# Edge loop of a four-layer graph network: the second layer's bias and the low attribute product on one half of the partitions each, next to each other on TensorE

## What was changed

The two rows of the bias move to partitions 64 and 96, and the bias product reads only partitions 64 to 127. The low attribute product reads only partitions 0 to 63, and so no longer adds the product of the two low parts. The order on TensorE changes: both high attribute products, then the bias of the second layer, then both low attribute products. The wait for `mishB` moves with the bias, ahead of the low attribute products.

```diff
-        b2_raw = mask[0:33, 1, :]
+        b2_raw = mask[:, 1, :]
+        beside = slice(DE, P)
+        B2_HI, B2_LO = (slice(at, at + 1) for at in (DE, DE + 32))
...
-            def first_layer(n, q, quad, g, g_use):
+            def first_layer(n, q, quad, g, g_use, bias=None):
...
                 for c in range(2):
                     f = slice((2 * p + c) * P, (2 * p + c + 1) * P)
-                    to = bank[p][:, 2 * c * P:2 * (c + 1) * P]
-                    eng.matmul(to, w1c_hi[:, f], eaT[:, k, :], start=False, stop=False, skip_group_check=True)
-                    mm = eng.matmul(to, w1c_lo[:, f], eaT[:, k, :], start=False, stop=True, skip_group_check=True)
+                    eng.matmul(bank[p][:, 2 * c * P:2 * (c + 1) * P], w1c_hi[:, f], eaT[:, k, :], start=False, stop=False,
+                               skip_group_check=True)
+                if bias is not None:
+                    second_bias(*bias)
+                for c in range(2):
+                    f = slice((2 * p + c) * P, (2 * p + c + 1) * P)
+                    mm = eng.matmul(bank[p][:, 2 * c * P:2 * (c + 1) * P], w1c_lo[0:DE, f], eaT[0:DE, k, :], start=False,
+                                    stop=True, skip_group_check=True)
                 mm.then_inc(s["preA"], 1)
 
-            def second_layer(n, q, scattering=True):
+            def second_bias(n, q, scattering):
+
+                need(eng, s["mishB"], n - 1)
+                mm = eng.matmul(bank[2 + q % 2][:, :], ones_r[beside, :], b2_rows[beside, :], start=True, stop=False,
+                                skip_group_check=True)
+                if scattering:
+                    mm.then_inc(s["scattered"], 1)
+
+            def second_layer(n, q):
...
-                need(eng, s["mishB"], n - 1)
                 to = bank[2 + p][:, :]
-                mm = eng.matmul(to, ones_r[:, :], b2_rows[:, :], start=True, stop=False)
-                if scattering:
-                    mm.then_inc(s["scattered"], 1)
...
                 if first:
-                    first_layer(n, q, quad, g, g_use)
+                    first_layer(n, q, quad, g, g_use, (n - 3, (q - 3) % 4, scatters) if second else None)
+                elif second:
+                    second_bias(n - 3, (q - 3) % 4, scatters)
                 if second:
-                    second_layer(n - 3, (q - 3) % 4, scattering=scatters)
+                    second_layer(n - 3, (q - 3) % 4)
```

More of the change, by code:

```diff
@@ L386, in _ @@
                 eng.dma_start(w1c_raw[half * DE:(half + 1) * DE, :], ins["L1_gnn_W1"][2 * D:2 * D + DE, :]).then_inc(s["w1c_in"], 16)
-                eng.dma_start(b2_raw[32 * half:32 * half + 1, :], ins["L1_gnn_b2"].rearrange("(a d) -> a d", a=1)).then_inc(s["b2_in"], 16)
+                eng.dma_start(b2_raw[(B2_HI, B2_LO)[half], :], ins["L1_gnn_b2"].rearrange("(a d) -> a d", a=1)).then_inc(s["b2_in"], 16)
             for c in range(FT):
@@ L990, in second_layer @@
                     eng.wait_ge(s["loA"], n + 2)
-                need(eng, s["mishB"], n - 1)
                 to = bank[2 + p][:, :]
-                mm = eng.matmul(to, ones_r[:, :], b2_rows[:, :], start=True, stop=False)
-                if scattering:
-                    mm.then_inc(s["scattered"], 1)
                 for c in range(NT):
                     hi, lo = h_hi[:, k, c, p * P:(p + 1) * P], h_lo[:, k, c, p * P:(p + 1) * P]
-                    eng.matmul(to, hi, w2_hi[:, c, :], start=False, stop=False)
-                    eng.matmul(to, hi, w2_lo[:, c, :], start=False, stop=False)
-                    mm = eng.matmul(to, lo, w2_hi[:, c, :], start=False, stop=(c == NT - 1))
+                    eng.matmul(to, hi, w2_hi[:, c, :], start=False, stop=False, skip_group_check=True)
+                    eng.matmul(to, hi, w2_lo[:, c, :], start=False, stop=False, skip_group_check=True)
+                    mm = eng.matmul(to, lo, w2_hi[:, c, :], start=False, stop=(c == NT - 1), skip_group_check=True)
                 mm.then_inc(s["preB"], 1)
@@ L1417, in _ @@
             eng.wait_ge(s["b2_in"], 32)
-            eng.tensor_copy(b2_rows[0:1, :], b2_raw[0:1, :]).then_inc(s["b2_done"], 1)
-            eng.tensor_copy(b2_rows[32:33, :], b2_raw[32:33, :]).then_inc(s["b2_done"], 1)
+            eng.tensor_copy(b2_rows[B2_HI, :], b2_raw[B2_HI, :]).then_inc(s["b2_done"], 1)
+            eng.tensor_copy(b2_rows[B2_LO, :], b2_raw[B2_LO, :]).then_inc(s["b2_done"], 1)
             eng.wait_ge(s["b2_done"], 2)
-            eng.tensor_tensor(b2_rows[32:33, :], b2_raw[32:33, :], b2_rows[32:33, :].bitcast(f32), ALU.subtract).then_inc(s["b2_done"], 1)
+            eng.tensor_tensor(b2_rows[B2_LO, :], b2_raw[B2_LO, :], b2_rows[B2_LO, :].bitcast(f32), ALU.subtract
+                              ).then_inc(s["b2_done"], 1)
             def sum_ff(t):
```

## The computation

```python
def mish(x):
    return x * jnp.tanh(jax.nn.softplus(x))
edge_feat = jnp.concatenate([x[src], x[dst], edge_attr], axis=-1)
h = mish(edge_feat @ W1 + b1)
messages = mish(h @ W2 + b2)
agg = jax.ops.segment_sum(messages, dst, num_segments=x.shape[0])
u = mish(jnp.concatenate([x, agg], axis=-1) @ W3 + b3)
out = u @ W4 + b4
# x + out, then a layer norm
```

## Where the time went without the edit

| what | value |
|---|---|
| median of 3 runs | 805.03 us (804.56 to 807.37) |
| the profiled execution | 808.34 us, span 806.6 us, mean granted TensorE clock 0.966 |
| busy over the span | TensorE 752.0 us (93%), VectorE 611.0 us (76%), ScalarE 425.8 us (53%), GpSimd 285.3 us (35%) |
| busy between 400 and 470 us, in the edge loop | TensorE 70.00 us, VectorE 64.47 us, ScalarE 57.77 us, GpSimd 43.43 us |
| granted clock between 330 and 640 us | 1.00 |
| chain that ended last | TensorE 76%, VectorE 14%, ScalarE 3% |

### Its profile

The page is one execution under the profiler, slowest core; times in us unless marked ns, Lnnn a source line. Parts: engine busy times, 40 slices in busy tenths (PEclk is TensorE's granted clock), DMA queues, the critical chain, the costliest instruction groups (busy, mean ns, idle before and its releaser), DMA issues.

```text
span 806.6 us, 13093 instructions
## 1 busy us (share of the span) xinstructions
PE 752.0 (93%) x3677; PEld 561.7 (70%) x3678; DVE 611.0 (76%) x1117; ACT 425.8 (53%) x841; POOL 285.3 (35%) x296
## 2 busy tenths in 40 slices
PE   6898888899899997999999999999999999779996
PEld 4666776563357445888888888888888744647774
DVE  7988778997546517899999999999999726545567
ACT  3443112341442206887888888878888524542340
POOL 2411301001230067666666666656650002262120
PEclk9999999999999998999999999999999999569999
DMA  9621405004100368876755555555560200000001
GB/s 239 212 93 65 139 1 193 16 1 144 27 0 1 130 163 209 193 179 165 174 117 123 117 123 123 122 113 121 123 120 7 79 1 20 1 1 1 0 0 52
DMA packets 41770, 74.83 MB, mean 93 GB/s; under 512 B 12771, under 2 KB 17275, under 8 KB 41358
## 3 DMA queue, kind: packets, MB, share of 16 engines
q0 software_dynamic: 18448, 46.33, 25.3%
q1 hardware_dynamic: 23294, 28.13, 11.1%
HBM read 66.85 MB, written 7.60 MB: 92 GB/s over the span
## 4 chain that ended last, share of the span: by engine, by line
PE 76%; DVE 14%; issue 3%; ACT 3%; POOL 1%; DMA 1%; DVEq 0%; ACTq 0%; SPq 0%; POOLq 0%
PE banks L735 9%; PE banks L1011 8%; PE banks L999 8%; PE banks L1000 8%; PE banks L998 8%; PE banks L741 4%; PE banks L742 4%; PE banks L743 4%; PE banks L976 4%; PE banks L764 2%; PE banks L1017 2%; PE banks L993 2%; PE banks L981 2%; PE banks L982 2%; DVE smx L1325 2%
## 5 line engine op out<-in xcount | busy, mean ns | idle before, releaser
L414 POOL DMA_INDIRECT WA<-dst_table,idx_now x68 | 114.0, 1676 | 20.7 <-issue 20.7
L999 PE MATMUL banks<-w_lo,h_hi 128*128 128x512 f32 x272 | 108.2, 398 | 0.0
L1000 PE MATMUL banks<-w_hi,h_lo 128*128 128x512 f32 x272 | 108.0, 397 | 0.0
L998 PE MATMUL banks<-w_hi,h_hi 128*128 128x512 f32 x272 | 107.7, 396 | 0.0
L405 POOL DMA_INDIRECT WA<-src_table,idx_now x68 | 72.8, 1070 | 36.7 <-POOL idx_now L401 26.3
L1011 PEld LDWEIGHTS banks<-oh,mB 128*128 128x128 f32 x600 | 77.4, 192 | 7.5 <-issue 1.5
L1011 PE MATMUL banks<-oh,mB 128*128 x600 | 74.2, 269 | 0.9 <-issue 0.9
L1462 DVE SCALAR_TENSOR_TENSOR mB<-uB,banks 128x512 f32<-128x512 f32 x68 | 46.8, 688 | 23.5 <-ACT uB L636 22.7
L634 ACT ACTIVATE uB<-uB 128x512 f32<-128x512 f32 x68 | 43.0, 633 | 33.2 <-DVE uB L1484 32.8
L1000 PEld LDWEIGHTS banks<-w_hi,h_lo 128*128 128x128 f32 x272 | 51.7, 190 | 12.0
L999 PEld LDWEIGHTS banks<-w_lo,h_hi 128*128 128x128 f32 x272 | 51.5, 189 | 11.8
(11 more groups left out here) (274 smaller groups left out, 1802.0 us busy)
## 6 DMA issues: line engine op xcount, KB each, us to landing
WA<-in_L_gnn_W SPq DMA_DIRECT2D x6, 1024.0 KB, 6.9
eaT<-eaT_dram SPq DMA_DIRECT2D x34, 128.0 KB, 2.3
WA<-in_L_gnn_W POOLq DMA_DIRECT2D x4, 1024.0 KB, 10.5
eaT_dram<-eaT_out SPq DMA_DIRECT2D x3, 1280.0 KB, 4.5
WA<-in_L_gnn_Ws SPq DMA_DIRECT2D x3, 1024.0 KB, 5.6
WA<-in_edge_attr SPq DMA_DIRECT2D x2, 768.0 KB, 10.3
WA<-src_table,idx_now POOLq DMA_INDIRECT x68, 3.5
WA<-dst_table,idx_now POOLq DMA_INDIRECT x68, 4.8
```

The source lines that it names most:

```text
L414: eng.indirect_dma_start(out=G[:, 2 * k + j, :], out_offset=None, in_=dst_table, in_offset=bass.IndirectOffsetOnAxis(ap=idx_now[:, k, 2 + ...
L998: eng.matmul(to, hi, w2_hi[:, c, :], start=False, stop=False)
L999: eng.matmul(to, hi, w2_lo[:, c, :], start=False, stop=False)
L1000: mm = eng.matmul(to, lo, w2_hi[:, c, :], start=False, stop=(c == NT - 1))
```

## Measured

Slower: a run takes 1.1% more time than it did.

The changed kernel takes 814.23 us (median of 4 runs, 812.13 to 818.69) against 805.01 us: 1.0112 times as long, 95% interval 1.0072 to 1.0153. It is slower by 9.2 us, where 799.5 us was forecast.

What follows compares the result with a forecast made beforehand. TensorE was taken to bound the edge loop: 0.23 us hidden in each of 65 steps, 15 us, would give 790 us. Since VectorE and ScalarE would then set the pace, 5.5 us was kept: 799.5 us, range 790.5 to 805.5.

Steps and rivals of the forecast that it cites:

- The halves run at once: Edge loop, TensorE: bias and low attribute products overlap on different row halves, hiding about 0.23 us a step; chance about 0.75.
- the upper bound of the gain: Edge loop, TensorE: about 0.23 us hidden in each of 65 steps, 15 us, for 790 us.
- the way to end slower: Edge loop, TensorE: no overlap and two costly row changes, 0.18 us times 65, for 817 us; slower 0.07.
- The 0.09 us: Price of one half/full array change on TensorE, from the product after the transposes: 0.21 instead of 0.12 us.
- The ring of VectorE and ScalarE: Edge loop: uB, two ScalarE passes, mB, next uB; nearly TensorE's step long, sets the pace, leaving 5.5 of 15 us.

## Review

### Why the prediction was wrong

**The cause.** TensorE's work goes from products over 128 rows to products over 64 rows and back in every step of the edge loop, and each of these two changes costs about 0.19 us. Some 0.09 us of it lie ahead of the change: the next start comes 0.21 us behind a 256-column product instead of 0.12. The other 0.11 us are a weight load in the open: behind a change it starts no earlier than its own matmul, while in the same place without a change it starts 0.11 us or more ahead, under the matmul before it. Running the two halves side by side gives back 0.23 us. The stretch of TensorE's work that holds these products, from the first high attribute product to the second product of the second layer, grew from 1.022 to 1.183 us in the median; 65 times 0.161 is 10.5 us, and the kernel lost 9.2 us (805.01 to 814.23). With the new order kept and all 128 rows read again, it took 805.67 us, like the kernel before (805.42). So the order and the earlier wait for `mishB` cost nothing that can be told from noise, and the half rows account for the loss. The Trainium skill states such a rule (TensorEngine Tiling (Array Packing), Key Properties): a change of the tiling mode, not merely of the tile, drains TensorE. The trace agrees, with the next start 0.21 us behind a 256-column product instead of 0.12, and it shows the load in the open besides.

**The halves run at once: right.** That the bias and the low attribute products overlap was given 0.75, and 0.23 us a step. The bias and the first low product start at the same time, and with both on the same half the stretch is 0.228 us longer and the kernel takes 825.39 instead of 814.23 us. The Trainium skill's rule that products in distinct row groups run concurrently (TensorE: Matmul & The Clock Gate, Part 3) holds here.

**The step that failed: the sum had no term for changing the rows.** The forecast took 15 us (0.23 us in 65 steps) as the upper bound of the gain, then cut it for VectorE; it counted the time that vanishes and none that appears. A price for a change stood only in the way to end slower, at 0.09 us for one change, and only together with halves that do not overlap. Both parts of that were off. The overlap came, and yet the kernel is slower; and a change costs 0.19 us, twice that price. That this way came to 817 us, near the 814.23 measured, is luck: it left out a saving of 0.23 us a step and half of the cost.

The 0.09 us were read from the first product behind the transposes, with 0.21 us to the next start instead of 0.12, and that was no cost. The last transpose of that step is

```profile
450.77 0.27 PE L976 MATMUL banks<-ident,WA 128*128 128x128 f32 x1
```

and the product behind it starts 0.03 us later, at 450.80, where the transposes are 0.11 us apart. So it started 0.08 us early and has 0.09 us more to the next start: 0.03 + 0.21 us is, to 0.01, an ordinary 0.11 + 0.12.

The price of a change, on the other hand, is shown by the runs. With two changes more per step the kernel took 846.05 us: the stretch is 0.50 us longer, less 0.12 for the product no longer hidden, is 0.19 for each. The same price comes from the changed kernel: (0.161 + 0.228) / 2 = 0.19. By the first of these the sum should have been 2 x 0.19 - 0.23, a loss of 0.15 us a step; 0.161 was measured.

**Overlap and price stood in the trace of the kernel before.** The forecast called the overlap inferred, since no row shows two products side by side. None of the rows that it quoted does, but in an earlier stage of the same trace, the attention layer, 16 products over 64 rows lie alternately on the two halves of the partitions (granted clock 1.00):

```profile
119.34 0.39 PE L742 MATMUL banks<-WA_r,hT_hi 128*128 128x512 f32 x1
119.57 0.40 PE L743 MATMUL banks<-WA_r,hT_lo 128*128 128x512 f32 x1
119.90 2.00 PE L840 MATMUL banks<-qT,kT 64*128 64x256 f32 x16
121.83 0.50 PE L741 MATMUL banks<-WA_r,hT_hi 128*128 128x512 f32 x1
122.16 0.39 PE L742 MATMUL banks<-WA_r,hT_hi 128*128 128x512 f32 x1
```

By their start times they run as eight pairs, whose two products start 0.006 or 0.007 us apart, and the pairs follow each other every 0.216 us; that is what a single 256-column product over 128 rows takes in the same layer (L863). The two changes are there too. L743 and L741 take 0.33 us to the next start instead of 0.23, and the 16 products take 1.93 us instead of 8 x 0.216 = 1.73: 0.40 us for two changes, much as in the edge loop.

**The ring of VectorE and ScalarE: right in kind, and stronger than forecast.** In the mish of the second layer these two engines wait for each other (uB on VectorE, two passes on ScalarE, mB on VectorE, and back). The forecast said that a shorter TensorE step would leave two thirds of the gain in the waits, and kept 5.5 us of 15. With the bias product left out altogether, 0.23 us less per step and no change of the rows, the kernel took 802.47 us: 3.0 us less, not 15.6. TensorE then waits ahead of the second layer for VectorE's `h_lo`, 10.8 us in 24 steps, and ScalarE waits for VectorE in 61 steps. So even at no cost for the changes this step had some 3 us to give. Upward there is little to cushion it: TensorE was already the busiest engine, and most of what is added to it comes out (0.161 us a step gave 9.2 of 10.5 us; with both products on the same half 0.389 gave 20.0 of 25.3).

**The chances.** Slower got 0.07. It rested on the joint failure of two things, no overlap and dear changes, while one unpriced cost was enough.

### What to carry to other kernels

Before halves of the array are paired, count the changes between full-row and half-row products that the pairing brings into the stream, and set them (0.19 us each here) against what overlaps; one product of 512 columns beside two of 256 hides only 0.23 us, so that two changes (0.39 us) eat it. By these numbers more half-row work would have to stand between two changes before it pays; by the same start times the eight pairs of the attention layer hide 8 x 0.216 = 1.73 us against 0.40, but no run here tried it in the edge loop. Search the whole trace for the pattern that a change brings in, other stages included: here the attention layer had both the overlap and its price. And where two other engines wait for each other in nearly every step, leave the work out altogether in one run first: that shows the most that hiding it can bring, here 3.0 us.

### What the runs showed of the hardware

- A change between 128 and 64 active rows costs 0.19 us in either direction for f32r products with 128 weight columns, at a granted clock of 1.00: a 256-column product between two changes takes 0.31 us from start to start instead of 0.12. The attention layer of the kernel before shows about 0.20 us for plain float32 products of 256 columns next to f32r ones.
- The cost is hardly visible as idle time. TensorE is busy for 70.00 of 70 us between 400 and 470 us in both kernels; the later start falls under the tail of the record before it (0.28 us, with the next start after 0.21 instead of 0.12), and the load inside records of 0.50 instead of 0.39 us. Starts, and the lead of a weight load over its matmul, show it.
- A product with half the rows is no faster: alone on its half, the 512-column bias with the load in the open takes 0.34 us to the next start (457.05 to 457.39), of which 0.11 is that load, and 0.23 us remain, as with 128 rows. Two such products on different halves run at once: the second of a pair started 0.003 us behind the first in the edge loop (median) and 0.006 or 0.007 us in the attention layer.
